# Cross-attention and feed-forward layer in fp32: other places for the second bias, four late product additions and the first context product

## The chip, the cores and the metric

The kernel runs on one core of a Trainium2 chip, as one program written engine by engine. The metric is the device time of one execution in microseconds (us), as a median of several.

## The reference, cut to what matters

There are 16 batches of 512 rows by 512 columns, each with a context of 77 rows. Everything is float32.

```python
def layer(x, ctx):
    xn = layernorm(x)
    Sim = (xn @ w1)[:, :, None] + (ctx @ w2)[:, None, :] + einsum('bid,bjd->bij', xn * w3, ctx) + b_sim
    A = softmax(Sim, axis=2)
    hq_hat = einsum('bij,bjd->bid', A, ctx)
    hc_bar = einsum('bi,bid->bd', softmax(Sim.max(axis=2), axis=1), xn)[:, None, :]
    x = x + concat([xn, hq_hat, xn * hq_hat, xn * hc_bar]) @ W_qv + b_qv
    hidden = layernorm(x) @ W1 + b1                      # 512 -> 2048
    imag = w_imag * sin(theta + 0.1 * hidden)
    q = hidden + (cos(theta) * w_real + sin(theta) * w_imag) * imag * 0.1
    return x + relu(q) @ W2 + b2                         # 2048 -> 512
```

## The kernel before, in words

Every matrix product is made of three matmuls on operands split into a high and a low part (`three`, L513 to L515; `stacked`, L521 and L522, does it for the context with stacked parts in two). TensorE multiplies and transposes; ScalarE makes the high part of an operand with a copy, VectorE the low part with a subtraction (`low`, L1045).

**One batch** `b` goes through the feed-forward layer in `FT` = 16 steps `f` of 128 hidden columns. In step `f` TensorE runs `hidden(f)`, twelve matmuls into `hid`, and `second(f - 3)`, twelve matmuls into `acc`. ScalarE turns `hid` into a phase (L868) and a hidden value (L871); VectorE reduces the phase (`reduce_phase`, L1167 and L1169); ScalarE takes the sine (L881); one step later VectorE adds the sine term (L1159), ScalarE makes the high part of the relu (L877) and VectorE the low part (`relu_low`, L1173). TensorE needs that low part two steps after.

**The attention of the next batch** `n = b + 1` is spread over the same 16 steps: the transposes of the normed rows in steps 0 and 1, the similarities in step 3, the softmax in steps 4 and 5 (`exponentials` on ScalarE, whose L894 needs the maximum of VectorE's L1194), the transposed probabilities `prob_turn` in step 8. They leave PSUM in two halves, one copied by ScalarE (L906, `stack_out`), the other by VectorE (L1214, `second_stack_out`), both written at step 9. `hq_hat(n, 0)` (L655) multiplies them by the context; on TensorE it stands in step 9, after `hidden(9)` and ahead of `second(6)`. The other products of the attention follow in step 10, and after them two steps of the feed-forward layer are caught up.

```python
if c == 0:
    pe.wait_ge(at_out, 2 * (n + 1))
    pe.wait_ge(hq_lo, 2 * (n + 1))
```

**The opening** does the attention of batch 0, and multiplies all context rows by one block of `W_qv`, in ten chunks `k` of 126 rows. For each, SyncE loads the rows (`rows_in`), TensorE transposes them (`turn`, L537), ScalarE makes five copies of the turned chunk (`high_parts`: L815 and four times L820), VectorE one (`low_part`), TensorE multiplies (`multiply`), VectorE adds `b_qv` (`product_add`, L1123), and the sum is stored in DRAM. SyncE does loads and stores in one written order, in which `rows_in(7)` stands behind the store of product 1. Chunks 0 to 5 are added in the opening; chunks 6 to 9 in steps 0 and 1 of batch 0, and GpSimd stores them (`late_product_out`). They lie in the buffer into which SyncE loads the rows of batch 1 at step 6 (`x_load`), after a wait for the four stores.

**Batch 0** has more to do in each step than the others: weights are loaded raw by SyncE, split by ScalarE (`w1_high` L861, `tile_high` L853) and VectorE (`w1_low(f + 2)` and `tile_low`, both L1045), and the split parts are stored in DRAM, from where later batches load them. SyncE loads the block of step `f + 2` in step `f`.

**The second bias** `b2` is added to the residual by `add_b2` (L1281), four instructions per batch. They have to stand behind the sums of the attention (step 11 of the batch before) and ahead of `add_first_part` in step 9, which waits for them.

The order is written out by hand for each engine, in `attention_first` and in `body`; an engine does its list in that order, and the waits sit in the functions.

Of the kernel before, what the change touches and what calls it, by code (L numbers as in the profile page):

```python
# [50 lines left out]
def xattn_ffn(nc, x, ctx_rows, w_sim, b_sim, W_qv, b_qv, W1, b1, theta, w_real, w_imag, W2, b2, out):  # L51
# [5 lines left out]
    FT = F // P  # L57
    CR = 126
    CN = -(-B * J // CR)
    JA = P - J  # L60
    JB = 2 * J - JA
    GAP = 6
# [24 lines left out]
    with ExitStack() as ctx:  # L87
# [422 lines left out]
        def _(pe):  # L510
# [15 lines left out]
            def turn_vectors():  # L526

                pe.wait_ge(s_cols_in, 96)
                pe.transpose(hid[:, 1, 0:NV], tmp_w[0:NV, 0:P], ident[0:NV, 0:NV]).then_inc(s_cols, 1)

            def turn(k):

                m = chunk_rows(k)
                pe.wait_ge(c_raw[k % 4], 16 * (k // 4 + 1))
                need(pe, c_tlo, k - 3)
                for c in range(C):
                    tr = pe.transpose(acc[:, k % 4, c * CR:c * CR + m], c_rows[k % 4][0:m, c * P:(c + 1) * P],  # L537
                                      ident[0:m, 0:m])
                tr.then_inc(c_tr, 1)

            def multiply(k):

                m = chunk_rows(k)
                pe.wait_ge(c_tlo, k + 1)
                if k == 0:
                    pe.wait_ge(s_w1q_lo, C)
                if k == 1:
                    pe.wait_ge(cols_done, 1)
                if k >= 2:
                    if k - 2 < GAP:  # L550
                        pe.wait_ge(c_out, k - 1)
                    else:
                        pe.wait_ge(c_copy, k - 1 - GAP)
                for c in range(C):
                    hq = c_turned[k % 4][:, :, c * CR:c * CR + m]
                    w = w1q[:, :, c]
                    three(hid[0:m, k % 2], hq[:, 0], hq[:, 1], w[:, 0], w[:, 1], c == 0, c == C - 1,
                          c_mm if c == C - 1 else None)
# [139 lines left out]
            def attention_first():  # L698
                pe.wait_ge(s_ident, 1)
                turn(0)  # L700
                turn_vectors()
                turn(1)
                multiply(0)
                tr_first(0, 0)
                tr_first(0, 1)
                turn(2)
                multiply(1)
                tr_first(0, 2)
                tr_first(0, 3)
                turn(3)  # L710
                multiply(2)
                sim(0, 0)
                turn(4)
                turn(5)
                sim_rows(0)
                multiply(3)
                spread_max(0)
                multiply(4)
                turn(6)
                turn(7)  # L720
                prob_turn(0)
                multiply(5)
                turn(8)
                turn(9)
                hq_hat(0, 0)
                multiply(6)
                pe.wait_ge(c_tlo, CN)
                products(0, 0, True)
                multiply(7)
                tr_second(0, 0)  # L730
                tr_second(0, 1)
                multiply(8)
                tr_second(0, 2)
                tr_second(0, 3)
                multiply(9)
# [299 lines left out]
        def _(ve):  # L1035
# [266 lines left out]
            def attention_first():  # L1302
                ve.wait_ge(s_cols, 1)
                ve.tensor_copy(cols[:], hid[:, 1, 0:NV]).then_inc(cols_done, 1)
                for c in range(C):
                    w1q_low(c)
                low_part(0)
                for t in range(RT):
                    stats_first(0, t)
                ve.wait_ge(s_mhalf, 5)  # L1310
                variance_of(st_x, mv_x, vareps_x, 0, RT, st1, ag1, va1)
                ve.wait_ge(cols_done, 1)
                phases()
                for t in range(RT):
                    norm_first(0, t)
                low_part(1)
                g_low(0)
                product_add(0)
                turned_low(0, 0, 0, full_done, t1_lo)
                turned_low(0, 1, 0, full_done, t1_lo)  # L1320
                low_part(2)
                turned_low(0, 2, 0, full_done, t1_lo)
                turned_low(0, 3, 0, full_done, t1_lo)
                product_add(1)
                sim_column(0)
                low_part(3)
                row_max(0)
                product_add(2)
                low_part(4)
                probabilities(0)  # L1330
                prob_low(0)
                product_add(3)
                low_part(5)
                second_stack_out(0)
                row_mean(0)
                ve.wait_ge(s_w0, 16)
                ve.wait_ge(s_w3, 16)
                w0_chunk(0, 0)
                context_low(0)
                low_part(6)  # L1340
                product_add(4)
                low_part(7)
                pr_chunk(0, 0)
                w0_low(0, 0)
                low_part(8)
                chunk_low(0, 0)
                low_part(9)
                first_tile_low(0)
                chunk(0, 1)
                first_tile_low(1)  # L1350
                product_add(5)
                for t in range(RT):
                    stats_first(1, t)
                chunk(0, 2)
                first_tile_low(2)
                amplitudes()
                chunk(0, 3)
                first_tile_low(3)
                for t in range(RT):
                    norm_first(1, t)  # L1360
                w1_low(0)
                w1_low(1)
                for q in range(1, 5):
                    ve.wait_ge(g_stored[q], g_stores(q, CN))
                for half in range(2):
                    pair = range(2 * half, 2 * half + 2)
                    attention_and_stats(0, 0, pair)
                    variance_of(st, mv, vareps, 2 * half, 2 * half + 2, st2, ag2, va2)
                    for t in pair:
                        norm_second(0, 0, t)  # L1370
                for t in range(RT):
                    turned_low(0, t, 0, t2_hi, t2_lo)
                add_b2(0, 0, 0)
                add_b2(0, 0, 1)
                ve.wait_ge(g_stored[0], g_stores(0, CN))

            def body(b, par, first, last):
                n, pn = b + 1, 1 - par
                for f in range(FT):
# [28 lines left out]
                        relu_low(g - 1, (f - 1) % FT)  # L1408
                    if f == 2 and not first:
                        add_last_part(b - 1, pn, False)  # L1410
                    if first and f < 2:
                        product_add(GAP + 2 * f)
                        product_add(GAP + 2 * f + 1)
                    if first and f < FT - 2:
                        w1_low(f + 2)
                    if f == NA + 1 and first:
                        for p in splits(f, last):
                            tile_low(p)
                    if f == 0:
                        add_b2(b, par, 2)  # L1420
                        add_b2(b, par, 3)
                    if last:
                        continue
                    if f == FT - 1:
                        add_b2(n, pn, 0)
                        add_b2(n, pn, 1)
                    if f == NA + 1:
                        attention_and_stats(n, pn)
                    if f == 3 and n + 1 < B:
# [46 lines left out]
        def _(po):  # L1476
# [96 lines left out]
            def body(b, par, first, last):  # L1573
                n, pn = b + 1, 1 - par
                for f in range(FT):
                    g = FT * b + f
                    if first and f == 0:
                        w1_store(0)
                        w1_store(1)
                    if first and f < FT - 2:  # L1580
                        w1_store(f + 2)
                    if first and f < 2:
                        for k in range(GAP + 2 * f, GAP + 2 * f + 2):
                            late_product_out(k)
                    if first:
                        for p in splits(f, last):
                            tile_store(p)
                    weights(b, f, first, last)
                    if last:
                        continue  # L1590
                    if f == 4 and n + 1 < B:
                        deviation_first(n + 1)
                    if f == NA + 1:
                        deviation_second(n)
                if first:
                    for s in range(NW2):
                        po.wait_ge(w_st[s], 16 * (STREAM // NW2))
                    for s in range(NW1):
                        po.wait_ge(w1_st[s], 16 * (FT // NW1))
# [25 lines left out]
```

## Time and profile before

| | us |
|---|---|
| median of 3 runs | 2023.63 |
| lowest, highest | 2021.65, 2024.2 |
| the profiled execution, device time | 2022.12 |
| its span, first to last instruction | 2020.3 |
| TensorE busy | 1980.5 (98% of the span) |
| VectorE busy | 1356.7 (67%) |
| ScalarE busy | 965.3 (48%) |
| mean granted TensorE clock | 0.996 |

The span is 1.8 us shorter than the device time of the same execution. A row in order of time gives the start, the duration, the engine and line, the operation with output and inputs, the shape, and how many like it were merged; brackets give the idle time before it and what ended it. Durations of neighbours overlap by about 0.1 us on VectorE and ScalarE, so what an instruction takes of its engine's list is the distance from its start to the next start.

### The profile page before, as it was taken

The page shows a single profiled execution, that of the slowest core. Times are in us where ns is not written, and L with a number is a line of the kernel's source. Part 1 is how long each engine was busy: PE and PEld are TensorE (multiplying, and loading weights), DVE is VectorE, ACT ScalarE, POOL GpSimd, SP SyncE. Part 2 cuts the span into 40 slices and gives each one's busy share as a digit, 9 for nine tenths or more (in the row PEclk, how much of TensorE's full clock was granted, in tenths as well). Part 3 has the DMA queues.
Part 4 walks back from the last instruction along what each step waited for, and adds up shares of the span by engine and source line. Part 5 has one row for each costly group of instructions (what it writes and reads, how often), then busy time and mean ns, then how long its engine had stood idle before and what let it go on. Part 6 is the DMA issues. An engine that isn't in the chain of part 4 may idle for free.

```text
span 2020.3 us, 25250 instructions
## 1 busy us (share of the span) xinstructions
PE 1980.5 (98%) x9057; PEld 1626.0 (80%) x9057; DVE 1356.7 (67%) x2406; ACT 965.3 (48%) x1669; POOL 401.1 (20%) x834
## 2 busy tenths in 40 slices
PE   6989999999999999999999999999999999999999
PEld 5767788888888888888888888888888888888887
DVE  6777675767767577675767767567675767767554
ACT  7464543635445363543636445363543636445343
POOL 0122222212122121122212122121122212121110
PEclk9999999999999999999999999999999999999999
DMA  7375856757477574766757476574766756467473
GB/s 261 121 263 188 288 178 175 238 150 223 136 214 218 152 231 127 229 180 173 238 148 224 138 217 216 151 230 128 227 182 174 235 148 222 142 196 217 136 209 124
DMA packets 143679, 386.22 MB, mean 191 GB/s; under 512 B 24995, under 2 KB 34539, under 8 KB 143556
## 3 DMA queue, kind: packets, MB, share of 16 engines
q0 software_dynamic: 83584, 304.31, 49.9%
q1 hardware_dynamic: 59828, 80.27, 12.6%
q8 instruction: 73, 1.20, 0.3%
q14 instruction: 50, 0.41, 0.1%
q10 hardware_dynamic: 144, 0.04, 0.0%
HBM read 343.81 MB, written 40.76 MB: 190 GB/s over the span
## 4 chain that ended last, share of the span: by engine, by line
PE 71%; DVE 15%; ACT 7%; issue 5%; DMA 1%; SPq 0%; DVEq 0%; POOL 0%; ACTq 0%
PE acc L513 13%; PE acc L514 13%; PE acc L515 13%; PE hid L513 8%; PE hid L515 8%; PE hid L514 8%; DVE ph L1169 3%; DVE h L1159 3%; PE mis L615 3%; ACT act L877 2%; DVE kk L1167 2%; DVE st_x L1058 2%; DVE tmp_w L1221 1%; ACT L881 1%; PE mis L521 1%
## 5 line engine op out<-in xcount | busy, mean ns | idle before, releaser
L513 PE MATMUL hid<-T,w1s 128*128 128x512 f32 x1024 | 403.8, 394 | 4.9 <-DVE ws L1045 4.3
L513 PE MATMUL acc<-ws,act 128*128 128x512 f32 x1024 | 404.1, 395 | 0.0
L515 PE MATMUL hid<-T,w1s 128*128 128x512 f32 x1024 | 399.8, 390 | 0.0
L514 PE MATMUL acc<-ws,act 128*128 128x512 f32 x1024 | 399.4, 390 | 0.0
L515 PE MATMUL acc<-ws,act 128*128 128x512 f32 x1024 | 399.4, 390 | 0.0
L514 PE MATMUL hid<-T,w1s 128*128 128x512 f32 x1024 | 399.3, 390 | 0.0
L868 ACT ACTIVATE ph<-hid,hbias 128x512 f32<-128x512 f32 x256 | 176.0, 688 | 407.2 <-PE hid L515 407.2
L877 ACT ACTIVATE act<-h 128x512 fp32r<-128x512 f32 x256 | 161.9, 632 | 390.6 <-DVE h L1159 369.4
L1173 DVE SCALAR_TENSOR_TENSOR act<-h,act 128x512 fp32r<-128x512 f32 x256 | 177.3, 693 | 185.7 <-ACT act L877 185.7
L1167 DVE TENSOR_SCALAR kk<-ph 128x512 f32<-128x512 f32 x256 | 108.8, 425 | 284.0 <-ACT ph L868 284.0
L1498 POOL DMA_DIRECT2D ws<-w2x_dram x240 | 127.6, 532 | 750.1 <-PE acc L515 739.8
L513 PEld LDWEIGHTS hid<-T,w1s 128*128 128x128 f32 x1024 | 192.9, 188 | 45.2 <-DVE ws L1045 4.7
L515 PEld LDWEIGHTS hid<-T,w1s 128*128 128x128 f32 x1024 | 192.5, 188 | 40.7
L515 PEld LDWEIGHTS acc<-ws,act 128*128 128x128 f32 x1024 | 192.5, 188 | 40.4
L514 PEld LDWEIGHTS hid<-T,w1s 128*128 128x128 f32 x1024 | 192.9, 188 | 38.8
L1492 POOL DMA_DIRECT2D w1s<-w1x_dram x240 | 129.5, 539 | 475.6 <-PE hid L515 460.0
L513 PEld LDWEIGHTS acc<-ws,act 128*128 128x128 f32 x1024 | 192.8, 188 | 38.4
L514 PEld LDWEIGHTS acc<-ws,act 128*128 128x128 f32 x1024 | 192.8, 188 | 38.3
L1159 DVE SCALAR_TENSOR_TENSOR h<-ph,camp,h 128x512 f32<-128x512 f32 x256 | 190.9, 746 | 0.0
L1169 DVE TENSOR_TENSOR ph<-ph,kk 128x512 f32<-128x512 f32 x256 | 177.3, 693 | 8.8
L871 ACT ACTIVATE h<-hid,cols 128x512 f32<-128x512 f32 x256 | 174.6, 682 | 0.0
L881 ACT ACTIVATE ph<-ph 128x512 f32<-128x512 f32 x256 | 157.9, 617 | 0.2
(172 smaller groups left out, 2760.2 us busy)
## 6 DMA issues: line engine op xcount, KB each, us to landing
w1s<-w1x_dram POOLq DMA_DIRECT2D x240, 512.0 KB, 4.5
ws<-w2x_dram POOLq DMA_DIRECT2D x240, 512.0 KB, 4.0
ws<-wqx_dram POOLq DMA_DIRECT2D x56, 512.0 KB, 4.5
X<-in_x SPq DMA_DIRECT2D x15, 1024.0 KB, 8.7
out_x<-X SPq DMA_DIRECT2D x15, 1024.0 KB, 4.6
xin<-in_x SPq DMA_DIRECT2D x14, 1024.0 KB, 6.8
w_raw<-in_L_ffn_W SPq DMA_DIRECT2D x32, 256.0 KB, 4.6
w1x_dram<-w1s POOLq DMA_DIRECT2D x16, 512.0 KB, 3.6
```

The lines of the kernel that those rows point to most:

```text
L513: pe.matmul(dst, w_hi, m_hi, start=start, stop=False)
L514: pe.matmul(dst, w_hi, m_lo, start=False, stop=False)
L515: mm = pe.matmul(dst, w_lo, m_hi, start=False, stop=stop)
L868: nc.scalar.activation(ph[:, f % 2], hid[:, f % 2], ACT.Identity, bias=hbias[:, f:f + 1], scale=HSCALE).then_inc(t_done, 1)
L871: nc.scalar.activation(h2[:, f % 2], hid[:, f % 2], ACT.Identity, bias=b1c[:, f:f + 1], scale=1.0).then_inc(h2_done, 1)
L877: nc.scalar.activation(act[:, f % 4, 0], h2[:, f % 2], ACT.Relu).then_inc(act_hi, 1)
L881: nc.scalar.activation(ph[:, f % 2], ph[:, f % 2], ACT.Sin, scale=TWO_PI_BELOW).then_inc(s_done, 1)
L1159: ve.scalar_tensor_tensor(out=h2[:, f % 2], in0=ph[:, f % 2], scalar=camp[:, f:f + 1], in1=h2[:, f % 2], op0=ALU.mult, op1=ALU.add).then_i ...
L1167: ve.tensor_scalar(kk[:], ph[:, f % 2], ROUND, -ROUND, ALU.add, ALU.add).then_inc(k_done, 1)
L1169: ve.tensor_tensor(ph[:, f % 2], ph[:, f % 2], kk[:], ALU.subtract).then_inc(r_done, 1)
L1173: ve.scalar_tensor_tensor(out=act[:, f % 4, 1], in0=h2[:, f % 2], scalar=0.0, in1=act[:, f % 4, 0].bitcast(F32), op0=ALU.max, op1=ALU.subtract
L1492: po.dma_start(w1s[:, s].rearrange("p a c k -> p (a c k)"), w1x_dram[f % FT].rearrange("p a c k -> p (a c k)")).then_inc(w1_in[s], 16)
```

## The change

Three things are moved; nothing is added or taken out.

- On TensorE `multiply(0)` stands ahead of `turn(1)`.
- `product_add` 6 to 9 on VectorE and their stores on GpSimd go from steps 0 and 1 of batch 0 to step 4.
- `add_b2` of tiles 0 and 1 goes from step 15 of the batch before (for batch 0: from the end of the opening) to step 5 of the batch itself; of tiles 2 and 3 from step 0 to step 8.

```diff
@@ attention_first, TensorE
                 turn_vectors()
+                multiply(0)
                 turn(1)
-                multiply(0)
                 tr_first(0, 0)
@@ attention_first, VectorE
-                add_b2(0, 0, 0)
-                add_b2(0, 0, 1)
                 ve.wait_ge(g_stored[0], g_stores(0, CN))
@@ body, VectorE
                         add_last_part(b - 1, pn, False)
-                    if first and f < 2:
-                        product_add(GAP + 2 * f)
-                        product_add(GAP + 2 * f + 1)
+                    if first and f == 4:
+                        for k in range(GAP, CN):
+                            product_add(k)
                     if first and f < FT - 2:
                         w1_low(f + 2)
                     if f == NA + 1 and first:
                         for p in splits(f, last):
                             tile_low(p)
-                    if f == 0:
+                    if f == 5:
+                        add_b2(b, par, 0)
+                        add_b2(b, par, 1)
+                    if f == 8:
                         add_b2(b, par, 2)
                         add_b2(b, par, 3)
                     if last:
                         continue
-                    if f == FT - 1:
-                        add_b2(n, pn, 0)
-                        add_b2(n, pn, 1)
@@ body, GpSimd
-                    if first and f < 2:
-                        for k in range(GAP + 2 * f, GAP + 2 * f + 2):
+                    if first and f == 4:
+                        for k in range(GAP, CN):
                             late_product_out(k)
```

On VectorE, step 8 of a middle batch (a plus is a row that stands here only after the change; `ph` and `h` are the phase and hidden value, `at_s` the stack of turned probabilities):

```order
 L1159 SCALAR_TENSOR_TENSOR h<-ph,camp,h 128x512
 L1173 SCALAR_TENSOR_TENSOR act<-h,act 128x512
+L1281 TENSOR_TENSOR X<-X,b_bc 128x512 x2
 L1234 SCALAR_TENSOR_TENSOR tmp_w<-w_sb,hb 128x512
 L1214 CAST at_s<-mis 103x512
```

The two bias additions of tiles 2 and 3 now stand between the low part of the relu and the copy of the stack.

On VectorE, step 4 of batch 0 (the `L1045` rows are `w1_low(6)` and `tile_low(3)`; `L1123` is `product_add`):

```order
 L1159 SCALAR_TENSOR_TENSOR h<-ph,camp,h 128x512
 L1173 SCALAR_TENSOR_TENSOR act<-h,act 128x512
+L1123 TENSOR_TENSOR X<-X,bqv_bc 126x512 x3
+L1123 TENSOR_TENSOR X<-X,bqv_bc 98x512
 L1045 TENSOR_TENSOR w1s<-w_raw,w1s 128x512
 L1045 TENSOR_TENSOR ws<-w_raw,ws 128x512
```

The four product additions stand in a row, ahead of both weight subtractions of that step and so ahead of the maximum of step 5.

On TensorE, the opening (`L537` is a chunk's transposes, `L529` those of the vectors; the first two matmuls of `multiply(0)` stand at its place in both):

```order
 L537 MATMUL acc<-ident,h 128x126 x4
 L529 MATMUL hid<-ident,tmp_w 128x72
-L537 MATMUL acc<-ident,h 128x126 x4
 L513 MATMUL hid<-T,act 126x512
 L514 MATMUL hid<-T,act 126x512
```

The transposes of chunk 1 leave this place and come back behind the twelfth matmul of the product.

## Rows read from the trace of the kernel before

**Rows 1.** The page: busy time, share of the span and instructions of each engine.
```profile
PE 1980.5 (98%) x9057; PEld 1626.0 (80%) x9057; DVE 1356.7 (67%) x2406; ACT 965.3 (48%) x1669; POOL 401.1 (20%) x834
```

**Rows 2.** Who waited for whom, TensorE: us in total, times, longest us.
```profile
PE mis L521 <- DVE at_s L1214: 9.7, 14, 6.1
...
PE hid L513 <- DVE ws L1045: 4.3, 1, 4.3
```

**Rows 3.** TensorE in order of time, step 9, a middle batch (start us, us, engine, line).
```profile
402.75 0.39 PE L514 MATMUL hid<-T,w1s 128*128 128x512 f32 x1
402.98 0.39 PE L515 MATMUL hid<-T,w1s 128*128 128x512 f32 x1
403.65 0.50 PE L521 MATMUL mis<-at_s,hqs 128*128 128x512 f32 x1 [0.28 <-DVE at_s L1214]
```

**Rows 4.** VectorE in order of time, the same place.
```profile
402.25 0.74 DVE L1234 SCALAR_TENSOR_TENSOR tmp_w<-w_sb,hb 128x512 f32<-128x512 f32 x1
402.91 0.68 DVE L1214 CAST at_s<-mis 103x512 fp32r<-103x512 f32 x1
```

**Rows 5.** ScalarE in order of time, the same place.
```profile
402.03 0.57 ACT L906 CAST at_s<-mis 128x512 fp32r<-128x512 f32 x1
```

**Rows 6.** VectorE, batch 0, steps 0 and 1: two bias additions and what follows them.
```profile
94.69 1.28 DVE L1281 TENSOR_TENSOR X<-X,b_bc 128x512 f32<-128x512 f32 x2
95.90 1.51 DVE L1045 TENSOR_TENSOR T<-mis,T 128x512 fp32r<-128x512 f32 x2
```

**Rows 7.** VectorE, the first instruction of step 6 of the middle batch.
```profile
387.94 0.43 DVE L1167 TENSOR_SCALAR kk<-ph 128x512 f32<-128x512 f32 x1 [2.53 <-ACT ph L868]
```

**Rows 8.** TensorE in order of time, the opening.
```profile
11.71 1.10 PE L537 MATMUL acc<-ident,h 126*128 126x126 f32 x4 [4.47 <-DMA h<-in_ctx]
12.46 0.77 PE L513 MATMUL hid<-T,act 128*126 128x512 f32 x1
...
17.44 1.03 PE L615 MATMUL mis<-ident,xin 128*128 128x128 f32 x8
```

**Rows 9.** VectorE in order of time, the opening.
```profile
9.83 0.68 DVE L1045 TENSOR_TENSOR act<-acc,act 128x504 fp32r<-128x504 f32 x1
```

**Rows 10.** ScalarE in order of time, the opening.
```profile
12.84 0.58 ACT L815 CAST act<-acc 128x504 fp32r<-128x504 f32 x1 [2.88 <-PE acc L537]
...
18.08 0.59 ACT L797 CAST T<-mis 128x512 fp32r<-128x512 f32 x1 [1.71 <-PE mis L615]
```

**Rows 11.** The chain that ended last: start us, us, what; the load of chunk 7.
```profile
27.52 10.51 DMA ph<-in_ctx
```

**Rows 12.** ScalarE in order of time, step 1 of batch 0.
```profile
95.12 0.59 ACT L804 COPY full<-mis 128x512 f32<-128x512 f32 x1
```

**Rows 13.** VectorE in order of time, step 5 of batch 0.
```profile
124.54 0.68 DVE L1194 TENSOR_REDUCE gmax<-mis 128x1 f32<-128x512 f32 x1
...
129.91 0.69 DVE L1045 TENSOR_TENSOR w1s<-w_raw,w1s 128x512 fp32r<-128x512 f32 x1
```

**Rows 14.** ScalarE in order of time, step 5 of batch 0.
```profile
125.41 0.67 ACT L894 ACTIVATE e_bc<-mis,gmax 128x512 f32<-128x512 f32 x1
```

**Rows 15.** TensorE in order of time, the start of step 7 of batch 0.
```profile
131.89 0.39 PE L513 MATMUL hid<-T,w1s 128*128 128x512 f32 x1
```

**Rows 16.** VectorE in order of time, step 15 of batch 0.
```profile
221.60 0.69 DVE L1045 TENSOR_TENSOR ws<-w_raw,ws 128x512 fp32r<-128x512 f32 x1
```

**Rows 17.** TensorE in order of time, steps 1 to 3 of batch 0.
```profile
96.73 0.63 PE L615 MATMUL mis<-ident,xin 128*128 128x128 f32 x4 [2.13 <-DVE T L1045]
...
104.56 0.46 PE L513 MATMUL mis<-T,gs 128*77 128x512 f32 x1 [3.63 <-DVE gs L1045]
...
108.72 0.63 PE L513 MATMUL hid<-T,w1s 128*128 128x512 f32 x1
```

**Rows 18.** Stretches of 2 us: us; PE, PEld, DVE, ACT, POOL busy; granted clock; DMA.
```profile
96.00:98.00 2.00, 1.07 (x9) 0.90 (x9) 1.83 (x4) 2.00 (x5) 0.70 (x2) 1.00 0.91 307
106.00:108.00 2.00, 2.00 (x6) 1.12 (x5) 1.30 (x3) 1.32 (x3) 0.00 (x0) 0.50 1.01 275
```

## The prediction, made before the change was run

> **What bounds the kernel now.** I read the page first: TensorE is busy for 98% of the span, VectorE for 67% [rows 1]. So an instruction of VectorE costs nothing by itself, and everything if TensorE waits for what stands behind it. Then who waited for whom, for TensorE alone: its longest total is for the copy of the turned probabilities at L1214, 9.7 us in 14 waits, one of them 6.1 us, so that 3.6 us are left for the other 13, or 0.28 us each [rows 2]. The engines in order of time show that place in a middle batch. The last matmul of `hidden(9)` starts at 402.98, the next one would start 0.23 us later, but `hq_hat` starts at 403.65, where VectorE's copy, started at 402.91 with 0.68 us to run, ends [rows 3, 4]. ScalarE's half of the same stack started at 402.03 and was done at 402.60, one microsecond before [rows 5]. So in every middle batch the path goes through VectorE's list at step 8, and there is no slack in it: TensorE waits already. The reader is to see in rows 3 and 4 that an instruction put ahead of the copy delays TensorE by its full length.
>
> **The bias additions in step 8.** Two additions of 128x512 now stand ahead of `tmp_w` and the copy. Where such a pair stood in batch 0, it started at 94.69 and the next instruction at 95.90: it takes 1.21 us of VectorE's list [rows 6]. `tmp_w` and the copy move by that, and `hq_hat` from 403.65 to about 404.86. The copy stands in step 9 of batches 0 to 14; 14 of these are middle batches (1 to 14), so 14 x 1.21 = 16.9 us. Behind the copy all three engines are late by the same amount, and none has to wait more for another. TensorE does not win it back, since it is the busy engine. The bounds per batch are 0 (if the copy were not what it waits for; rows 3 and 4 speak against it) and 1.28 (the pair from its start to its end).
>
> **The bias additions in step 5** stand ahead of step 6, before whose first instruction VectorE was idle for 2.53 us [rows 7]; that covers 1.21 us, and 1.3 us are left. I cost it at nothing; without the cover it would be 1.21 us in the phase of step 6, which TensorE needs only two steps later. In the last batch there is no attention and nothing stands behind the additions. The additions taken from steps 0 and 15 were hidden in middle batches: TensorE has no wait there in rows 2. Taking them away gives nothing.
>
> **The end of batch 0** is the exception. There two of them stood ahead of the low half of the last weight tile, at 221.60 [rows 16], for which TensorE waited 4.3 us [rows 2]. Of their 1.21 us I take 0.8 as gained, since ScalarE's half of that tile will be the next to be late; bounds 0 and 1.21.
>
> **The late product additions.** Taken from steps 0 and 1 of batch 0, they gain little: VectorE's next work there waits for ScalarE's copy, done at 95.12 + 0.59 = 95.71, and started at 95.90, only 0.2 us later [rows 6, 12]; I take 0.3 us with what follows, bounds 0 and 2 x 1.21. In step 4 they are four in a row, 4 x 0.605 = 2.4 us, ahead of the maximum of step 5 (124.54, done at 125.22), for which ScalarE then waits with `e_bc` (125.41) [rows 13, 14]. Net of the 0.3 gained and of the 0.2 between the two, ScalarE and with it VectorE's next weight subtraction are late by 1.9 us. That one, `w1_low(7)`, started at 129.91 [rows 13], now at 131.8, and is done at 132.5; `hidden(7)` started at 131.89 [rows 15] and would now, with the 0.3, start at 131.6. TensorE waits 0.9 us, and again in the next steps until it is late by the whole 1.9. The cover was there (1.3 us between 130.6 and 131.89), but is smaller than the shift. With the two additions of step 8 the copy of batch 0 is late by 1.9 + 1.21. On the queues: GpSimd's four stores now stand behind its `w1` store of step 4, and SyncE's load of the rows of batch 1, at step 6, waits for them; the next weight load stands behind it. I take it that they land just in time. Were they late, each microsecond would go into the next weight block; bound for this, about 4 us more. Batch 0: 1.9 + 1.2 - 0.8 = 2.3 us, bounds 0 and 6.
>
> **The first product ahead of the second turn.** TensorE stood idle for 4.47 us until chunk 1 came at 11.71; the product ran from 12.46 to 17.44, 4.98 us [rows 8]. Its operand was ready at 9.83 + 0.68 = 10.5 [rows 9]. Ahead, it runs from 10.5 to 15.5, and TensorE's normed transposes could start 1.4 us earlier. But chunk 1 is now turned at 15.5 instead of 11.71, 3.8 us later, and ScalarE copies chunk 1 (12.84) before it copies the normed transposes (18.08), with only 1.71 us of idle time ahead of those [rows 10]. So these copies, and all that ScalarE does behind them without a pause, are late by 3.8 - 1.7 = 2.1 us at most. The path then goes through the load of chunk 7, issued at 27.52 behind a store that waits for VectorE, and 10.51 us under way [rows 11]. That is long because many transfers share the engines, and a load issued 2 us later among the same bytes need not land 2 us later. I take 0.7 us, between 0 (it lands as before) and 2.1 (it is late by the whole). A gain of 1.4 is excluded by ScalarE's list.
>
> **The sum.** 16.9 + 2.3 + 0.7 = 19.9 us. Against the profiled execution, 2022.12, this gives 2042.0. The median of the runs, 2023.63, is 1.5 above that execution and the lowest run 0.5 below it; I forecast the median and take 2043.
>
> **A rule that would give another sum: the clock.** After 2.13 us without work at step 1 of batch 0, the stretch behind it shows a granted clock of 1.00, its full level, 2.4 GHz; after 3.63 us, it fell to 0.50, that is 1.2 GHz, and twelve matmuls took from 104.56 to 108.72, 4.16 us, where they take 12 x 0.23 = 2.76 otherwise: 1.4 us lost [rows 3, 17, 18]. The new wait is 0.28 + 1.21 = 1.5 us, shorter than the one that did no harm, and it comes after work without a gap. So I count no loss. The Trainium skill, "TensorE: Matmul & The Clock Gate", section "A second HAM failure mode: psum-queue depth-cycling", says that idle times which are short, if frequent enough between groups of matmuls, make the clock go back and forth. By that rule the rival below would hold.
>
> **Rivals.**
> - *The clock falls at each new wait.* For it: it fell after 3.63 us. Against: not after 2.13. Time: 14 x 1.4 = 20 us more, 2063. Chance 0.05.
> - *The copy is not what decides* (the other side: not slower). If TensorE's wait ended with something 1.2 us or more later than VectorE's copy, the additions in step 8 would vanish in it, and only 2.3 + 0.7 = 3.0 us would be left: 2025 to 2026.6, within 0.2% of before. It decides from the point where another input of `hq_hat` comes later than 404.86. Against it: ScalarE's half is done at 402.60, and the wait is put down to L1214 14 times. Chance 0.04.
> - *It comes out faster.* The opening is the only place where TensorE's idle time is filled with work: 1.4 us if ScalarE's copies were not late. For the whole to be faster the additions of step 8 must be hidden as well. 2019 or so; chance 0.02.
> - *The stores hold up batch 0.* The load of the rows of batch 1 waits for the four stores, and the weight block behind it is late by some 4 us: 2047. Chance 0.09.
> - That the change doesn't do what it says is excluded: VectorE's list shows the additions at both places.
>
> **The numbers.** The forecast has 0.80, with a range of its own from 2039 to 2047. What a measurement can tell from no change is about 0.2%, 4 us. Slower by more holds the forecast, the clock and the stores, 0.94 in all; within it is the copy that does not decide, 0.04; faster 0.02. The range of 8 in 10 goes from 2038 (16.9 alone on the lowest run, 2021.65) to 2051 (14 x 1.28 + 6 + 2.1 = 26.0 on the highest, 2024.2, rounded up).
>
> **What would show it.** Right: TensorE waits for L1214 some 1.5 us in each of 14 batches, 20 us and more in total, with a granted clock of 1.00 behind each; middle batches longer by 1.2 us each and otherwise alike; step 6 without a new wait. In batch 0, small waits at `hidden(7)` to `hidden(9)` for the low part of `w1`. Wrong: the wait for L1214 unchanged, a clock of 0.50 behind it, or an opening that is shorter when chunk 7 is turned.

## The result, and the profile after

| | before | the change |
|---|---|---|
| median of 4 runs, us | 2023.47 | 2044.74 |
| lowest to highest, us | 2021.65 to 2024.2 | 2044.24 to 2048.39 |
| the profiled execution, device time | 2022.12 | 2044.98 |
| its span | 2020.3 | 2043.1 |
| mean granted TensorE clock | 0.996 | 0.994 |

The change is slower: ratio 1.011, 95% interval 1.0097 to 1.0123, 21.3 us between the medians and 22.8 us between the two spans. The engines have the same work [rows 1]:

```profile
PE 1985.1 (97%) x9057; PEld 1627.7 (80%) x9057; DVE 1358.9 (67%) x2406; ACT 965.1 (47%) x1669; POOL 400.0 (20%) x834
```

Who waited for whom, for TensorE, after the change (us in total, times, longest us):

```profile
PE mis L521 <- DVE at_s L1214: 26.3, 15, 5.9
PE hid L513 <- DVE act L1045: 5.5, 3, 3.3
...
PE hid L513 <- DVE w1s L1045: 4.2, 3, 2.8
PE hid L513 <- DVE ws L1045: 3.5, 1, 3.5
```

The wait for the copy of L1214 was 9.7 us in total [rows 2] and is 26.3. Without the one in batch 0 (5.9 us; 6.1 before) it is 20.4 us in 14 waits, 1.46 us each on average, where there were 13 of 0.28. Twelve of the 14 are 1.47 to 1.49 us, one is 1.83, and the last, in batch 14, is 0.88: before, the copy of that batch was done in time and TensorE did not wait. Below it a wait that was not there on this scale: 4.2 us for the low part of `w1`.

**A middle batch.** VectorE, then TensorE, at the place of [rows 3, 4]:

```profile
408.11 0.69 DVE L1173 SCALAR_TENSOR_TENSOR act<-h,act 128x512 fp32r<-128x512 f32 x1 [0.70 <-ACT act L877]
408.71 1.29 DVE L1281 TENSOR_TENSOR X<-X,b_bc 128x512 f32<-128x512 f32 x2
409.92 0.75 DVE L1234 SCALAR_TENSOR_TENSOR tmp_w<-w_sb,hb 128x512 f32<-128x512 f32 x1
410.58 0.68 DVE L1214 CAST at_s<-mis 103x512 fp32r<-103x512 f32 x1
```

```profile
409.23 0.39 PE L514 MATMUL hid<-T,w1s 128*128 128x512 f32 x1
409.45 0.39 PE L515 MATMUL hid<-T,w1s 128*128 128x512 f32 x1
411.32 0.50 PE L521 MATMUL mis<-at_s,hqs 128*128 128x512 f32 x1 [1.48 <-DVE at_s L1214]
```

The pair of additions starts at 408.71, `tmp_w` at 409.92: 1.21 us. The copy starts at 410.58, and `hq_hat` 0.74 us later, as before. From the start of the last matmul of `hidden(9)` to that of `hq_hat` it was 0.67 us [rows 3]; it is 1.87. A granted clock of 1.00 stands behind the wait. Each of these two rows has a stretch, its length, the busy time of PE, PEld, DVE, ACT and POOL, and then the granted clock, third from the end, with the DMA engines' busy share and GB/s behind it:

```profile
409.00:411.00 2.00, 0.84 (x4) 0.38 (x2) 2.00 (x4) 0.37 (x2) 0.53 (x1) 1.00 0.73 236
411.00:413.00 2.00, 1.68 (x7) 1.40 (x8) 1.88 (x4) 1.49 (x3) 0.00 (x0) 1.00 0.80 252
```

The chain that ended last has one row per middle batch for the statistics of L1058 in step 3. Before and after (start us, us, what):

```profile
251.58 2.47 DVE st_x L1058 x4
...
372.89 2.46 DVE st_x L1058 x4
...
494.24 2.46 DVE st_x L1058 x4
```

```profile
256.82 2.47 DVE st_x L1058 x4
...
379.36 2.47 DVE st_x L1058 x4
...
501.93 2.46 DVE st_x L1058 x4
```

A batch took 121.3 us and takes 122.6. Over the twelve distances from the second batch to the fourteenth the mean goes from 121.31 to 122.58, 1.27 us more, and carried on to all 14 middle batches that is 14 x 1.27 = 17.7 us.

**Step 5** has no new wait. VectorE still sits idle before step 6 for 1.32 of the 2.53 us [rows 7]:

```profile
391.20 0.69 DVE L1173 SCALAR_TENSOR_TENSOR act<-h,act 128x512 fp32r<-128x512 f32 x1 [0.70 <-ACT act L877]
391.81 1.29 DVE L1281 TENSOR_TENSOR X<-X,b_bc 128x512 f32<-128x512 f32 x2
394.42 0.43 DVE L1167 TENSOR_SCALAR kk<-ph 128x512 f32<-128x512 f32 x1 [1.32 <-ACT ph L868]
```

**Batch 0.** It starts at 88.95 (88.06 before), and its `hq_hat` at 159.55 (153.59 before). TensorE in order of time:

```profile
133.45 0.50 PE L513 MATMUL hid<-T,w1s 128*128 128x512 f32 x1 [0.76 <-DVE w1s L1045]
...
139.77 0.50 PE L513 MATMUL hid<-T,w1s 128*128 128x512 f32 x1 [0.56 <-DVE w1s L1045]
...
149.25 0.79 PE L513 MATMUL hid<-T,w1s 128*128 128x512 f32 x1 [2.84 <-DVE w1s L1045]
...
159.55 0.80 PE L521 MATMUL mis<-at_s,hqs 128*128 128x512 f32 x1 [5.89 <-DVE at_s L1214]
```

The first two waits are of the foretold kind, 0.76 and 0.56 us. The third is 2.84 us, and behind it is a weight load. The chain shows how long it was under way, before and, with the late store that lands ahead of it, after:

```profile
133.79 8.15 DMA w_raw<-in_L_ffn_W
```

```profile
129.32 6.39 DMA hqw_dram<-X
...
136.60 10.10 DMA w_raw<-in_L_ffn_W
```

SyncE issued it 2.8 us later, and it took 10.10 us instead of 8.15. The four late stores had landed by then, at 129.32 + 6.39 = 135.71: SyncE waits for them ahead of the load of the rows, and issues this load only behind that one. ScalarE, which splits these weights, was idle for 6.14 us, where it was 4.20:

```profile
139.90 0.68 ACT L871 ACTIVATE h<-hid,cols 128x512 f32<-128x512 f32 x1
146.72 0.62 ACT L861 CAST w1s<-w_raw 128x512 fp32r<-128x512 f32 x1 [6.14 <-DMA w_raw<-in_L_ffn_W]
```

**The end of batch 0** waits 3.50 us instead of 4.3 [rows 2], as foretold. **The sum** of the two profiles: 0.89 in the opening, 4.35 in batch 0 (from its start to step 3 of batch 1: 163.52 before, 167.87 after), 17.7 in the middle batches, 22.9 in all, against 22.8 between the spans.

### The profile page after: what moved, and what is told of

Same layout as the page of the kernel before. It is cut to its first block, busy times and chain, and to the rows that moved or that the text cites. A ratio compares the mean times of both kernels' runs of the same rounds, so it can differ in the third digit from the quotient of the medians.

```text
span 2043.1 us, 25250 instructions
## 1 busy us (share of the span) xinstructions
PE 1985.1 (97%) x9057; PEld 1627.7 (80%) x9057; DVE 1358.9 (67%) x2406; ACT 965.1 (47%) x1669; POOL 400.0 (20%) x834
## 4 chain that ended last, share of the span: by engine, by line
PE 69%; DVE 17%; ACT 7%; issue 5%; DMA 2%; POOL 0%; ACTq 0%; DVEq 0%; SPq 0%
PE acc L513 13%; PE acc L514 13%; PE acc L515 13%; PE hid L513 7%; PE hid L515 7%; PE hid L514 7%; DVE ph L1169 3%; DVE h L1159 3%; PE mis L615 2%; ACT act L877 2%; DVE kk L1167 2%; DVE st_x L1058 2%; DVE tmp_w L1221 1%; ACT ph L868 1%; PE mis L521 1%
## 5 line engine op out<-in xcount | busy, mean ns | idle before, releaser
L1159 DVE SCALAR_TENSOR_TENSOR h<-ph,camp,h 128x512 f32<-128x512 f32 x256 | 190.9, 746 | 0.0
```

The source lines that it names most:

```text
L1159: ve.scalar_tensor_tensor(out=h2[:, f % 2], in0=ph[:, f % 2], scalar=camp[:, f:f + 1], in1=h2[:, f % 2], op0=ALU.mult, op1=ALU.add).then_i ...
```

## The experiments

Eleven kernels were timed against the kernel before. In the table, "opening" is the start of `hidden(0)` of batch 0, "hq_hat 0" the time from there to `hq_hat` of batch 0, and "batch" the mean distance of middle batches; these three come from one profile of each kernel. The ratio of a run is to executions of the kernel before that belong to it, with medians of 2023.91 us (e_undo8, e_step8, e_first, e_late), 2023.08 (e_behind, e_copyfirst, e_four8, e_best) and 2022.80 (e_xload, e_stores4, e_best1).

| | median, us | ratio to before, 95% | opening | hq_hat 0 | batch |
|---|---|---|---|---|---|
| before | 2023.47 | | 88.06 | 65.53 | 121.31 |
| the change | 2044.74 | 1.0097 to 1.0123 | 88.95 | 70.60 | 122.58 |
| e_undo8 | 2027.18 | 1.001 to 1.0028 | 88.73 | 69.57 | 121.33 |
| e_step8 | 2044.35 | 1.0091 to 1.0121 | 91.64 | 65.55 | 122.68 |
| e_first | 2024.30 | 0.9993 to 1.0012 | 89.65 | 64.20 | 121.32 |
| e_late | 2027.41 | 1.0007 to 1.0027 | 88.01 | 69.77 | 121.32 |
| e_behind | 2028.24 | 1.0016 to 1.0037 | 87.93 | 71.76 | 121.37 |
| e_copyfirst | 2019.65 | 0.9968 to 0.9987 | 89.23 | 68.47 | 120.80 |
| e_four8 | 2073.97 | 1.0236 to 1.0267 | 90.24 | 70.80 | 124.66 |
| e_xload | 2043.46 | 1.0085 to 1.0115 | 87.38 | 68.13 | 122.68 |
| e_stores4 | 2025.00 | 1.0002 to 1.0021 | 88.12 | 67.00 | 121.32 |
| e_best1 | 2014.86 | 0.9945 to 0.9975 | 88.27 | 64.69 | 120.77 |
| e_best | 2014.17 | 0.9945 to 0.9974 | 89.81 | 62.97 | 120.78 |

### Step 8 put back (e_undo8)

```diff
-                    if f == 8:
+                    if f == 0:
                         add_b2(b, par, 2)
                         add_b2(b, par, 3)
```

> The change, with the additions of tiles 2 and 3 put back from step 8 to step 0; all else as changed. Theory (the copy of L1214 sets TensorE's start at step 9, so each microsecond ahead of it in step 8 is lost 14 times): the 14 waits for L1214 in middle batches go back from 1.46 us to 0.28 us each, the distance between middle batches from 122.56 to 121.3 us, the time falls by 14 x 1.25 = 17.5 us plus 1.2 us in batch 0: about 2026 us. Rival (the second additions in step 5, or the missing ones at steps 0 and 15, shift the phase and cost part of it): the distance stays above 121.3 and the time is 2030 us or more.

Measured: 2027.18 us, batches 121.33 us apart, 13 middle waits of 0.27 us each and none in batch 14, as before. Everything that the change loses in the middle batches comes from the place of these two additions; those in step 5, which stay in this kernel, cost nothing. The rival is out.

### Step 8 alone (e_step8)

The same lines the other way round, in the kernel before.

> The kernel before, with one edit: the additions of tiles 2 and 3 at step 8 instead of step 0. Theory: 14 waits of 1.46 us for L1214, batches 122.56 us apart, 17.5 us in the middle batches and 1.2 us in batch 0: 2023.5 + 18.7 = 2042 us. Rival (it takes the additions of step 5 as well): less than half of that, below 2033 us.

Measured: 2044.35 us, 20.4 us over its comparison, 1.7 us more than expected; batches 122.68 us apart. Eleven of the twelve distances behind that mean are 122.5 to 122.6; one is 124.46. In that batch the clock fell:

```profile
1501.70:1511.70 10.00, 10.00 (x50) 8.37 (x49) 8.00 (x18) 3.98 (x8) 1.58 (x3) 1.00 0.58 178
1511.70:1521.70 10.00, 8.17 (x30) 6.25 (x29) 7.85 (x14) 3.01 (x6) 1.05 (x2) 0.83 0.37 118
1521.70:1531.70 10.00, 10.00 (x45) 8.24 (x44) 7.13 (x12) 4.18 (x7) 0.53 (x1) 1.00 0.25 75
```

The granted clock is 1.00, 0.83, 1.00: a third of the middle stretch ran at the half clock. But the wait in it is not one of the usual 1.47 us; it is 1.83 us, and so is the wait at the same place of the change, where the clock stayed at 1.00. TensorE in e_step8, then in the change:

```profile
1514.03 0.50 PE L521 MATMUL mis<-at_s,hqs 128*128 128x512 f32 x1 [1.83 <-DVE at_s L1214]
```

```profile
1514.64 0.50 PE L521 MATMUL mis<-at_s,hqs 128*128 128x512 f32 x1 [1.83 <-DVE at_s L1214]
```

In both, VectorE stands idle for 0.50 us between two instructions of L1221 in step 7, which it does in no other middle batch; why is open. The distance of the batch is 1.94 us above the usual in e_step8 and 0.30 in the change, so the fall of the clock cost 1.6 us. `hq_hat` of batch 0 is not later in e_step8 (65.55 against 65.53), where 1.2 us were expected; against e_undo8 the change has it 1.03 us later. The weight load of step 9 is what differs: it is issued at 137.38 and ScalarE starts on it at 144.06, so it took at most 6.7 us, where it took 8.15 before, and that hides the additions.

### The first product alone (e_first)

```diff
                 turn_vectors()
+                multiply(0)
                 turn(1)
-                multiply(0)
```

> The kernel before, with one edit: the first context product ahead of the second chunk's transposes. Theory (ScalarE's copies of chunk 1 come later and push its copies of the normed transposes; the load of chunk 7 is issued 2.5 us later and lands 0.75 us later, since the DMA engines are busy with the same bytes): the last product of the opening and with it batch 0 starts 0.9 us later than before, 2024.4 us, which a time alone can't tell. Rival (the 0.9 us of the changed kernel come from VectorE's missing additions at the end of the opening or from another execution's spread): batch 0 starts at 88.06 us as before, or earlier.

Measured: 2024.3 us, ratio 1.0003, interval 0.9993 to 1.0012: no difference that can be measured. Its profile has batch 0 at 89.65, 1.6 us later than before, but the column "opening" takes the worth from that number: the six profiles without the edit lie between 88.01 and 91.64, mean 88.98, and the seven with it between 87.38 and 90.24, mean 88.87. The load of chunk 7 took 10.5 us before, 13.04 in e_step8, whose opening has the same instructions and ended 3.6 us later:

```profile
27.29 13.04 DMA ph<-in_ctx
```

One profile of each can't tell 0.7 us from this. What is seen in every one with the edit is the step ahead of it: ScalarE's first copy of the normed transposes, 18.08 before [rows 10], starts at 19.79 in the change, and chunk 7 is loaded from 30.07 instead of 27.52 and takes 8.71 us instead of 10.51. Where the chain shows this load, it takes 8.3 to 8.8 us in the kernels with the edit and 10.4 to 13.0 in those without. So the load's landing took up most of the delay.

### The late product additions alone (e_late)

The edit is that of the change at `product_add` and `late_product_out`.

> The kernel before, with one edit: the four late product additions and their stores at step 4 of batch 0. Theory: ScalarE's e_bc of step 5 is 2.2 us later, and the load of the weights of step 9, issued some 2.3 us later, takes longer than the 8.15 us of before, because the four stores share the DMA engines with it; hq_hat of batch 0 starts 4 us later than before, and the time is 2027.5 us. Rival (the stores don't matter, only VectorE's list does): the load takes 8.2 us again, hq_hat is 1.9 us late, 2025.4 us.

Measured: 2027.41 us, ratio 1.0017 (1.0007 to 1.0027). `hq_hat` of batch 0 starts 4.19 us later than before. `e_bc` is 2.8 us late (128.23), 0.6 more than expected: VectorE's step 4 was 0.57 us late already ahead of the moved additions (L1159 at 121.93, 121.36 before). The load is issued at 136.69 and takes 9.44 us:

```profile
136.69 9.44 DMA w_raw<-in_L_ffn_W
```

### The stores without the additions (e_stores4)

```diff
@@ body, GpSimd, in the kernel before; VectorE as before
-                    if first and f < 2:
-                        for k in range(GAP + 2 * f, GAP + 2 * f + 2):
+                    if first and f == 4:
+                        for k in range(GAP, CN):
                             late_product_out(k)
```

> The kernel before, with one edit: the four late product stores at step 4 of batch 0 on GpSimd; VectorE's additions stay in steps 0 and 1. This is the late part of the change without its work on VectorE. Theory (the late loss has two parts, 2.2 us of VectorE's list and some 1.3 to 2 us of DMA traffic): e_bc of step 5 where it was before, the weight load of step 9 issued as before but 9.4 us or more under way instead of 8.15, hq_hat later by 1.3 us, 2024.5 us. Rival (the load is longer only because it is issued later): 8.2 us under way, no change.

Measured: 2025.0 us (1.0002 to 1.0021). `e_bc` is where it was (125.40), and the load takes 9.54 us. The chain, and ScalarE, which then starts on these weights:

```profile
126.45 6.61 DMA hqw_dram<-X
...
133.94 9.54 DMA w_raw<-in_L_ffn_W
```

```profile
143.50 0.62 ACT L861 CAST w1s<-w_raw 128x512 fp32r<-128x512 f32 x1 [5.69 <-DMA w_raw<-in_L_ffn_W]
```

`hq_hat` is 1.5 us later. SyncE's load of the rows is issued at 133.51, 0.15 us later than before: the last store landed at 133.06 and held SyncE for 0.1 us at most. So the wait is not the reason. But the expectations' reason, that the four stores share the DMA engines with the weight load, can't hold either, since they had landed 0.9 us before that load was issued.

What they change is the traffic behind them. From 130 to 132 us the DMA engines were busy for 4% of the time before (11 GB/s) and are at 100% here (377 GB/s), and GpSimd issues its weight store of step 4 (L1552) at 126.99 instead of 124.92 and the next one (L1546) at 131.78 instead of 130.89. While the weight load of step 9 was under way, GpSimd's queue moved 1.02 MB before and moves 1.48 MB here. The other profiles agree that stores at step 4 go with a longer load: 9.1 to 11.2 us in the seven kernels that have them (e_xload, where the rows are not ahead, apart), and 6.7 (e_first and e_step8, at most), 8.15 (before) and 8.60 (e_best1) in those without. That it is this backlog which makes it longer is read from these numbers; no run moves the backlog alone.

Of the 4.2 us of e_late, 1.5 are the stores and 2.7 are VectorE's list, by subtraction.

### The load of the rows behind the weights (e_xload)

```diff
@@ body, SyncE, in the change
-                    if f == 6:
+                    if f == (7 if first else 6):
                         if first:
```

> The change, with SyncE's load of the rows of batch 1 one step later (step 7), behind the raw weights of step 9 instead of ahead of them. Theory (in batch 0 the chain goes through that weight load, 10.1 us under way in the change, and it is long because of what shares the DMA engines with it): the load takes some 5 us, ScalarE's w1 copy waits 1 us or less for it instead of 6.1, hq_hat of batch 0 starts 4 us earlier, about 2041 us. Rival (VectorE's shifted list sets hq_hat of batch 0 all the same): hq_hat earlier by less than 1.5 us, 2043.5 us or more.

Measured: 2043.46 us, ratio 1.0100 against 1.0110 for the change, with intervals that overlap: no difference. The weights of step 9 came in time; ScalarE waited 0.56 us for them instead of 6.14:

```profile
139.54 0.62 ACT L861 CAST w1s<-w_raw 128x512 fp32r<-128x512 f32 x1 [0.56 <-DMA w_raw<-in_L_ffn_W]
...
149.91 0.62 ACT L861 CAST w1s<-w_raw 128x512 fp32r<-128x512 f32 x1 [4.59 <-DMA w_raw<-in_L_ffn_W]
```

But the next weight block now queues behind the rows and is waited for 4.59 us, and `hq_hat` is only 2.5 us earlier than in the change, which is between the two expectations. Both paths, the load and VectorE's list, are close to each other in batch 0: taking one away uncovers the other. One of the twelve distances is 124.47 here, for the same reason as in e_step8: in the same batch the wait for L1214 is 1.82 us, and the clock falls to 0.50 behind it.

### The additions behind the copy (e_behind)

```diff
@@ body, VectorE, in the change
                     if f == NA - 1 and not last:
                         second_stack_out(n)
                         w0_low(n, 0)
+                    if f == NA - 1:
+                        add_b2(b, par, 2)
+                        add_b2(b, par, 3)
...
-                    if f == 8:
-                        add_b2(b, par, 2)
-                        add_b2(b, par, 3)
```

> The change, with the additions of tiles 2 and 3 behind the copy of the stack and the subtraction of L1045 that follows it, at the start of step 9, instead of ahead of both in step 8. VectorE has the same work in the same batch, only the copy no longer stands behind it. Theory: the 14 waits for L1214 fall back to 0.28 us, the batches to 121.3 us; what is late by 1.2 us instead is add_first_part, whose end TensorE needs some 2.9 us later in the kernel before; about 2026 us, as with the additions at step 0. Rival (VectorE's list of steps 8 to 10 is too full, whatever the order): the loss stays, 2035 us or more, with new waits for L1258 or L1045 in step 10.

Measured: 2028.24 us, batches 121.37 us apart. The same two instructions, moved behind three others in the same list, cost nothing in the middle batches:

```profile
409.10 0.68 DVE L1214 CAST at_s<-mis 103x512 fp32r<-103x512 f32 x1
409.87 0.69 DVE L1045 TENSOR_TENSOR w0s<-tmp_w,w0s 128x512 fp32r<-128x512 f32 x1
410.48 1.29 DVE L1281 TENSOR_TENSOR X<-X,b_bc 128x512 f32<-128x512 f32 x2
```

VectorE is not too full; only the order ahead of L1214 counts. The 2 us over expectation are in batch 0 (71.76 to `hq_hat`, 2.2 more than in e_undo8, with the weight load under way for 11.24 us instead of 10.21).

### The copy first (e_copyfirst)

```diff
@@ body, VectorE, in the change
                     if f == NA - 1 and not last:
-                        second_stack_out(n)
                         w0_low(n, 0)
...
+                    if f == NA - 2 and not last:
+                        second_stack_out(n)
                     if f == 8:
                         add_b2(b, par, 2)
```

> The change, with the copy of L1214 moved to the place right behind the low part of the relu in step 8, ahead of the two additions and of tmp_w. Theory: it is done 0.7 us earlier than in the kernel before, so even the 0.28 us of wait go; 14 x (1.26 + 0.28) = 21.5 us less than the change, and 1.9 us less in batch 0: about 2021 us. The late tmp_w costs nothing, since its product is needed in step 10. Rival (the delayed tmp_w and w0s become the bound): waits for w0s in step 10 and at least 2030 us.

Measured: 2019.65 us, ratio 0.9978 (0.9968 to 0.9987): faster than the kernel before. The copy starts at 405.01, right behind the low part of the relu, and `hq_hat` follows `hidden(9)` without a gap, 0.22 us from start to start:

```profile
405.51 0.39 PE L514 MATMUL hid<-T,w1s 128*128 128x512 f32 x1
405.74 0.39 PE L515 MATMUL hid<-T,w1s 128*128 128x512 f32 x1
405.96 0.39 PE L521 MATMUL mis<-at_s,hqs 128*128 128x512 f32 x1
```

Batches are 120.80 us apart, 1.8 us less than in the change and 0.5 less than before. `tmp_w`, which stands behind the additions here, 1.8 us behind the start of the copy, held nobody up.

### All four additions ahead of the copy (e_four8)

```diff
@@ body, VectorE, in the change
-                    if f == 5:
+                    if f == 8:
                         add_b2(b, par, 0)
                         add_b2(b, par, 1)
-                    if f == 8:
                         add_b2(b, par, 2)
                         add_b2(b, par, 3)
```

> The change, with all four additions at step 8 ahead of the copy. Theory: the cost goes with what stands ahead of the copy, 2.42 us instead of 1.21: waits of 0.28 + 2.42 = 2.7 us, batches 123.8 us apart, 14 x 1.21 + 1.2 = 18 us above the change: 2063 us, with a granted clock of 1.00. Rival (the clock falls at waits as long as this): in some or all of the 14 places it shows 0.50 behind the wait and twelve matmuls take up to 4.2 us, 1.4 us more each, up to 2083 us.

Measured: 2073.97 us, between the two. Twelve of the 14 waits are 2.68 us, as foretold; the first is 3.04, the last 2.09. Most of the rest is the clock. Rows of the chain, and then stretches of 2 us behind the wait in three batches, with columns as above:

```profile
385.91 2.46 DVE st_x L1058 x4
...
509.63 2.47 DVE st_x L1058 x4
...
634.99 2.46 DVE st_x L1058 x4
...
758.72 2.47 DVE st_x L1058 x4
```

```profile
421.40:423.40 2.00, 2.00 (x11) 1.65 (x10) 1.30 (x3) 1.16 (x2) 0.43 (x1) 1.00 0.00 0
545.10:547.10 2.00, 2.00 (x6) 1.60 (x5) 0.83 (x2) 1.15 (x2) 0.00 (x0) 0.50 0.00 0
670.50:672.50 2.00, 2.00 (x11) 1.65 (x10) 1.30 (x3) 1.15 (x2) 0.53 (x1) 1.00 0.03 8
```

From 385.91 to 509.63 it is 123.72 us, which is the list of VectorE alone (122.56 + 1.2); to 634.99 it is 125.36, 1.64 more. In the first of these batches the clock stays at 1.00, in the second it is 0.50, and six matmuls start in 2 us instead of eleven. Of the twelve distances, six are 123.7 us, five 125.3 and one 126.9, and the clock is low behind the wait in just the six longer ones: behind the 3.04 us, and behind five of the twelve waits of 2.68. The same wait lowers the clock in one batch and not in the next.

### The faster version (e_best, e_best1)

```diff
@@ body, VectorE, in the kernel before
                     if f == NA - 1 and not last:
-                        second_stack_out(n)
                         w0_low(n, 0)
...
+                    if f == 5:
+                        add_b2(b, par, 0)
+                        add_b2(b, par, 1)
                     if f == 0:
                         add_b2(b, par, 2)
...
-                    if f == FT - 1:
-                        add_b2(n, pn, 0)
-                        add_b2(n, pn, 1)
...
                     if f == NA - 2:
+                        second_stack_out(n)
                         w0_chunk(n, 0)
```

With it the two additions at the end of VectorE's opening go, as in the change. e_best has the edit of e_xload too.

> The kernel before with three edits: the copy of L1214 right behind the low part of the relu in step 8; the additions of tiles 0 and 1 at step 5; in batch 0 SyncE's load of the next rows one step later, behind the weight load of step 9. Theory: 14 x 0.28 = 3.9 us from the waits, 0.6 us for batch 0's copy, 0.8 us from the end of batch 0, and 2 to 4 us because the weights of step 9 no longer queue behind 1 MB of rows: about 2015 us. Rival (in batch 0 the chain goes through VectorE's list and not through that load): 2018 to 2019 us.

> The faster version without its third edit: the kernel before with the copy of L1214 first and the additions of tiles 0 and 1 at step 5, the load of the rows of batch 1 where it was. Theory: the copy and step 5 give 14 x 0.28 and more, 0.6 and 0.8: 2018 us, so that the load's place is worth some 4 us. Rival (the load's place is worth nothing): 2014.5 us as with all three.

Measured: 2014.17 and 2014.86 us, both 0.4% faster than before. The load's place can't be told from nothing in the time; in the profiles it makes `hq_hat` of batch 0 1.7 us earlier. The copy's place is worth more than the wait it removes: 0.54 us per batch, some 7 us in the 13 middle batches that had the wait, for a wait of 0.28.

## Why the prediction came out as it did

- **What bounds the kernel, and the additions in step 8** (forecast 16.9 us): right in mechanism and place; e_undo8, e_step8 and e_behind show it from three sides. The usual wait grew by 1.20 us and a batch by 1.27, against 1.21. Of the difference 0.03 us is the one batch with a wait of 1.83, shared among twelve; for the rest I have no row. The step has one exception: in batch 14 TensorE did not wait for the copy before, so there was a little slack, and the new wait is 0.88 us.
- **The additions in step 5** (nothing) and those taken from steps 0 and 15 (nothing in middle batches): right, e_undo8.
- **The end of batch 0** (0.8 us gained): the wait fell from 4.3 to 3.5.
- **The late product additions** (2.3 us for batch 0 in all): this term was mis-sized; it measured 4.35. VectorE's part, with `e_bc` 1.9 us late, is 1.8 us late in the change (2.72 less the 0.89 of the opening). What I took at nothing was the effect of the four stores. I had looked only at whether SyncE waits for them, and took them to land just in time. They do, but the weight load that SyncE issues afterwards is 10.10 us under way instead of 8.15. With that the terms close: 1.83 + 1.95 + 1.21 - 0.80 = 4.2 of the 4.35. e_stores4 shows the stores alone to make the load 9.54 us and `hq_hat` 1.5 us late. It was inside the bounds. It is not the rival "the stores hold up batch 0", whose wait is 0.1 us at most: the stores had landed, and the traffic that they had pushed back was still there. How large this term comes out is in part chance: in e_step8, with no edit near it, the load was at least 1.4 us shorter than before.
- **The first product** (0.7 us): 0.89 in the pair of profiles, but the spread of the opening is larger than that, and e_first gives no difference. The delay of ScalarE and of the issue of chunk 7 was there; that it costs anything is not shown.
- **The clock**: it stayed at 1.00 in all middle batches of the profiled execution, so the forecast held. But the reason I gave, that a shorter wait than one that did no harm does none, is too simple: e_step8 and e_xload each lost 1.6 us to the clock in one batch, behind a wait of 1.83 and 1.82 us, shorter than the 2.13 that did no harm; behind the waits of 1.46 to 1.49 us, twelve in each of three kernels, it never fell. The Trainium skill, "TensorE: Matmul & The Clock Gate", section "A second HAM failure mode: psum-queue depth-cycling", says that frequent short idle times between groups of matmuls let the clock go back and forth. In e_four8 it does go back and forth, with one wait of 2.68 us per batch; in the change, with 1.48 us, it does not.
- **The sum**: 19.9 us forecast, 21.3 measured between medians. Between the profiled executions it is 22.8: 17.7 in the middle batches (16.9 forecast), 4.35 in batch 0 (2.3) and 0.89 in the opening (0.7). The rival in which the copy does not decide is excluded.

## What to carry to other kernels

Where the busy engine waits for one instruction of another, even by 0.3 us in 121, that engine's list ahead of it is the path: look for what can go behind it before looking for where something can go. The share of busy time says nothing about it; VectorE was idle for a third of the time and 1.2 us of its work cost 1.2 us. A transfer that is moved has to be priced at its new place not only by who waits for it, but by the traffic that it pushes back: here four stores that landed in time still went with a later load that took 1.4 us longer.

## What the runs showed of the hardware that was not expected

- The granted clock fell after five of twelve waits of 2.68 us in e_four8, at the same place of the same program. A wait of 1.83 us came before a fall in e_step8 and e_xload and not in the change. At step 1 of batch 0 the clock fell after 1.98 us in the change, where the kernel before kept 1.00 after 2.13 [rows 17, 18]. The stretch behind that wait, in the kernel before and in the change:

```profile
98.00:100.00 2.00, 2.00 (x11) 1.66 (x10) 1.30 (x3) 1.20 (x3) 0.00 (x0) 1.00 0.90 241
```

```profile
98.00:100.00 2.00, 1.93 (x8) 1.52 (x7) 1.95 (x4) 1.22 (x3) 0.00 (x0) 0.50 0.00 0
```

- A wait of 0.28 us cost 0.5 us: without it (e_copyfirst) the first matmul of `hq_hat` starts 0.22 us after the last one of `hidden(9)` instead of 0.67, and the second 0.24 us after the first instead of 0.34.
- One load of 252 KB, issued at 27.5 and 27.3 us of the opening, took 10.5 and 13.0 us in two executions with the same instructions ahead of it; issued at 30.1 in the change, it took 8.7.
